# Output of each pair stored by two engines: partitions 0 to 63 from the sync engine, 64 to 127 from ScalarE

## The chip, the cores and the metric

The kernel runs on 8 cores of one Trainium2 chip. Each core computes 4 of the 32 samples, and no core talks to another. The metric is the device time of the slowest core, in microseconds (us).

## The reference, cut to what matters

The input x has 32 samples of 56 rows of 128 numbers; a context of 1500 rows of 128 numbers goes with each sample. Four residual blocks follow one another:

```
x = x + gated cross attention of layernorm(x) with the context
x = x + mixture of 8 experts (2 chosen) and a shared expert, of layernorm(x)
x = x + masked cross attention of layernorm(x) with the context
x = x + mixture of 8 experts (2 chosen) and a gated shared expert, of layernorm(x)
return x
```

What is stored is the last x, 56 rows of 128 float32 numbers a sample.

## The kernel before, in words

A core's four samples are two **pairs**. In each pair one sample lies on partitions 0 to 55 and the other on partitions 64 to 119, so that a tile of a pair has 128 partitions (PAIR is 128, HALF is 64) by 128 float32 numbers (D). The output tile `x_out` is 128 partitions by 2 pairs by 128 numbers; the output in memory, `d["out"]`, has the same order.

The order of the work is written out by hand in `STEPS` (lines 71 to 95). Each engine has its own program: it walks this list and emits its part of each step. TensorE makes the products into PSUM, ScalarE copies and applies activations, VectorE does the rest, GpSimd a few small things, and the sync engine (SP) issues every load at the start of its program (lines 479 to 508) and the two stores at its end (lines 510 to 513). ScalarE issues one DMA, a load of one row of 1 KB, at line 806, ahead of all its other work.

The end of the list is the last expert layer. TensorE makes the down projections (`dn`), and VectorE adds them to x, one `comb` step after another. Each `comb` of pair s increments `comb_done[s]` (line 1163). The last one of each pair writes `x_out` and not `x` (line 1156, issued as a plain addition at line 1159). In the list `comb:1,4,0` ends pair 0 and `comb:1,4,1`, the very last step, ends pair 1. ScalarE's last step of the list is the activation of the tile `1,5`, several steps ahead of that.

SP waits until `comb_done[s]` has its full count, stores the whole tile of the pair as one DMA of 128 rows of 512 bytes (64 KB), does the same for the other pair, and waits for the semaphore `stored` (16 for each DMA). Behind the programs of all engines stands one closing exchange of semaphores, in which each engine drains (`DRAIN`) and waits for the others; the trace puts it on line 229, where the block ends.

Of the kernel before, what the change touches and what calls it, by code (L numbers as in the profile page):

```python
# [15 lines left out]
HALF = 64  # L16
PAIR = 2 * HALF
PAIRS = SAMPLES // 2
# [129 lines left out]
def emptying(kind, *at):  # L148
# [13 lines left out]
COMBS = [[[step for step in SCHEDULE if step[0] == "comb" and step[1] == layer and step[3] == s] for s in range(PAIRS)]  # L162
         for layer in range(2)]
# [3 lines left out]
def due(*step):  # L167
    return DUE[step]
# [59 lines left out]
def build(nc, d):  # L228
    with ExitStack() as ctx:
        def sb(name, shape, dt=F32):  # L230
            return ctx.enter_context(nc.sbuf_tensor(name, shape, dt))

        def sem(name):
            return ctx.enter_context(nc.semaphore(name))
# [51 lines left out]
        x_out = sb("x_out", [128, PAIRS, D])  # L286
# [67 lines left out]
        stored = sem("stored")  # L354
# [23 lines left out]
        comb_done = [sem(f"comb_done{s}") for s in range(PAIRS)]  # L378
# [4 lines left out]
        def filled(name):  # L383
            return AT[name] + 1
# [76 lines left out]
        @block.sync  # L461
        def _(sp):
            def load_rows(s, half, c):

                first = BR * (2 * s + half) - SHIFT[s]
                some = slice(4 * c * D, 4 * (c + 1) * D)
                sp.dma_start(rows[:, s, half, 4 * c:4 * c + 4, :].rearrange("p j e -> p (j e)"),  # L467
                             rows_dram[first:first + 128, some]).then_inc(rows_loaded[s][half][c], 16)

            def load_up0(part):  # L470
                some = slice(128 * UP0_PARTS[part][0], 128 * UP0_PARTS[part][-1] + 128)
                sp.dma_start(up[0][:, :, some], d["up0"][:, :, some]).then_inc(up_in[0][part], 16)

            def load_cols(s, c):
                some = slice(c * CHUNK, (c + 1) * CHUNK)
                sp.dma_start(cols[:, s].rearrange("p h j r -> p h (j r)")[:, :, some], cols_dram[s][:, :, some]  # L476
                             ).then_inc(cols_loaded[s, c], 16)

            sp.dma_start(x_in[:, :, :], d["x"]).then_inc(x_loaded, 16)
            sp.dma_start(first_w[:, :], d["first_w"]).then_inc(first_in, 16)  # L480
            for half in range(2):
                load_rows(0, half, 1)
            sp.dma_start(second_w[:, 0:2 * D + 1], d["second_w"][:, D - 1:3 * D]).then_inc(second_in, 16)  # L483
            load_rows(0, 1, 0)
            load_rows(0, 0, 0)
            load_rows(0, 1, 2)
            load_rows(0, 0, 2)
            sp.dma_start(selT[:, :], d["selT"]).then_inc(sel_loaded, 16)  # L488
            sp.dma_start(second_w[:, 2 * D + 1:], d["second_w"][:, 3 * D:D - 1 + sum(LOADED.values())]).then_inc(values_in, 16)  # L489
            load_cols(1, 2)  # L490
            load_cols(1, 1)
            load_cols(1, 0)
            load_rows(1, 1, 1)
            load_rows(1, 0, 1)
            load_rows(1, 1, 2)
            sp.dma_start(mask_u8[:, :], d["mask"]).then_inc(mask_in, 16)
            load_rows(1, 0, 0)
            sp.dma_start(third_w[:, :], d["third_w"]).then_inc(third_in, 16)
            load_rows(1, 0, 2)
            load_rows(1, 1, 0)  # L500
            load_up0(2)
            load_up0(0)
            sp.dma_start(down[0][:, :, :], d["down0"]).then_inc(down_in[0], 16)
            load_up0(1)
            some = slice(GATED_TILES[0], GATED_TILES[-1] + 1)
            sp.dma_start(spread[:, some, :], d["spread1"][:, some, :]).then_inc(spread_in, 16)
            sp.dma_start(down[1][:, :, :], d["down1"]).then_inc(down_in[1], 16)
            sp.dma_start(up[1][:, :, :], d["up1"]).then_inc(up_in[1][0], 16)

            for s in range(PAIRS):  # L510
                sp.wait_ge(comb_done[s], len(COMBS[0][s]) + len(COMBS[1][s]))
                sp.dma_start(d["out"][:, s, :], x_out[:, s, :]).then_inc(stored, 16)
            sp.wait_ge(stored, 16 * PAIRS)

        @block.gpsimd
        def _(pool):
# [285 lines left out]
        @block.scalar  # L802
        def _(act):
            rows_first = 2 * D + sum(LOADED.values()) - 2
            await_once(act, zeroed, 3)
            act.dma_start(bias_rows[0:1, :], d["second_w"][0:1, rows_first:rows_first + sum(BIAS_ROWS.values())]
                          ).then_inc(bias_rows_in, 16)

            def copy(name, out):
                act.wait_ge(ring_filled, filled(name))  # L810
                act.copy(out, ring(name)[0:out.shape[0], 0:out.shape[1]]).then_inc(emptied(name), 1)  # L811

            for kind, *at in SCHEDULE:
                name = fill_of(kind, *at)
                if kind == "fuse" and at != [1]:
                    copy(name, {0: fused[:, :], 2: A1[:, :], 3: everywhere[:, 0:2 * D]}[at[0]])
                elif kind == "qs":
                    act.wait_ge(ring_filled, filled(name))
                    act.activation(qsT[:, :, :, 0:S].rearrange("p k h q -> p (k h) q"), by_sample(ring(name)[:, 0:2 * PR]),
                                   ACT.Identity, bias=W["bq_s"]).then_inc(emptied(name), 1)  # L820
                elif kind == "mean":

                    await_once(act, zeroed, 9)
                    act.wait_ge(ring_filled, filled(name))
                    act.activation(meanT[:, :], ring(name)[:, 0:GT], ACT.Identity, bias=share_of_one[:, 0:1]
                                   ).then_inc(emptied(name), 1)
                elif kind == "xnT":
                    copy(name, xnT[:, columns(span(*at[1:]))])
                elif kind == "exp":
                    layer, s, c = at  # L830
                    act.wait_ge(max_done, due("top", layer, s))
                    act.activation(chunk_of_prob(s, c), chunk_of_prob(s, c), ACT.Exp,  # L832
                                   bias=top[:, s:s + 1], accum_out=total[:, s, c:c + 1]
                                   ).then_inc(exp_done, 1)
                elif kind == "s2exp":
                    act.wait_ge(s2_sub, 1)
                    act.activation(s2[:, :, :], s2[:, :, :], ACT.Exp).then_inc(s2_exp, 1)
                elif kind == "p2":
                    copy(name, p2T[:, :])
                elif kind == "flip":  # L840
                    s, half, c = at
                    act.wait_ge(ring_filled, filled(name))
                    act.copy(cols[:, s, half, 4 * c:4 * c + 4, :], keys(ring(name), s)).then_inc(emptied(name), 1)
                elif kind == "turn":
                    layer, s, c = at
                    copy(name, pT[:, s, 4 * c:4 * c + 4, :].rearrange("p j t -> p (j t)"))
                elif kind == "on":
                    copy(name, onT[:, columns(span(at[1]))])
                elif kind == "qw":
                    copy(name, qk[:, columns(span(*at))])  # L850
                elif kind == "gate":

                    act.wait_ge(ring_filled, filled(name))
                    act.activation(gate[:, at[0], :], ring(name)[:, 0:D], ACT.Tanh, scale=0.5).then_inc(emptied(name), 1)
                elif kind == "lg":
                    layer, *pair = at
                    some = lg[:, span(*pair), 0:E + layer]
                    act.wait_ge(lg_sub, due(kind, *at))
                    act.activation(some, some, ACT.Exp).then_inc(lg_exp, 1)
                elif kind == "tile":  # L860
                    layer, t, *pair = at
                    M, n = tile_rows(layer, t), width(span(*pair))
                    act.wait_ge(ring_filled, filled(name))
                    z, out = ring(name)[0:M, 0:n], sg[0:M, AT[name] % RING, 0:n]
                    if (kind, *at) in BY_TANH:
                        act.activation(out, z, ACT.Tanh, scale=0.5).then_inc(silu_done, 1)
                    else:
                        act.activation(out, z, ACT.Silu).then_inc(silu_done, 1)  # L868

        @block.vector  # L870
        def _(dve):
# [403 lines left out]
```

## Time and profile before

| what | value |
|---|---|
| runs of before | 85.65, 87.18 and 94.45 us, median 87.18 |
| time of the profiled execution | 84.84 us |
| its span on the slowest core | 83.1 us (82.4 to 83.1 over the cores) |
| granted TensorE clock | 1.0 of full speed on all cores (0.999 on core 4) |
| TensorE matmul busy | 78.1 us (94%), 952 instructions |
| VectorE busy | 56.4 us (68%), 208 instructions |
| ScalarE busy | 43.0 us (52%), 106 instructions |
| GpSimd busy | 8.6 us (10%), 30 instructions |
| DMA of the core | 5212 packets, 11.22 MB |

The span goes from the first to the last instruction of a core; the time of the execution is 1.7 us longer. Busy times are of the slowest core. Issuing a DMA is not counted as busy: such an instruction stands in the trace under the queue of its engine (SPq for the sync engine, ACTq for ScalarE), and "landing" is the time from the start of the issue until the DMA's semaphore has its full count.

### The profile page before, as it was taken

How to read it: one execution, taken by the hardware profiler on the slowest of the kernel's cores; microseconds unless marked ns; L12 is line 12 of the kernel's file. 1: busy time of each engine (PE TensorE's matmuls, PEld its weight loads, DVE VectorE, ACT ScalarE, POOL GpSimd, SP SyncE). 2: the span in 40 equal slices, each digit the busy share in tenths (PEclk: the TensorE clock that was granted, in tenths of full speed). 3: DMA queues.
4: the chain of work that ended last, by engine and by line, in shares of the span. 5: the costliest groups of instructions: out<-in, count | busy, mean ns of one | idle time of the engine just before them, and what ended most of it. 6: DMA issues, size and time to landing. Idle time of an engine off the chain costs nothing.

```text
span 83.1 us, 2435 instructions; the slowest of 8 cores (82.4 to 83.1 us)
## 1 busy us (share of the span) xinstructions
PE 78.1 (94%) x952; PEld 64.3 (77%) x952; DVE 56.4 (68%) x208; ACT 43.0 (52%) x106; POOL 8.6 (10%) x30
## 2 busy tenths in 40 slices
PE   4999999999998999899999989999989999999980
PEld 4999573756987968699999532898969987889970
DVE  0342765779599835869999795945436679999920
ACT  0605261877496136897424058888239887434000
POOL 6650000000060020200002002000202000000000
DMA  0899999999999999985000000000000000000011
GB/s 14 143 232 265 312 276 302 340 318 308 328 314 336 331 273 335 313 305 234 21 0 8 0 0 4 0 8 0 0 0 0 8 0 0 0 8 0 0 32 32
DMA packets 5212, 11.22 MB, mean 135 GB/s; under 512 B 497, under 2 KB 2674, under 8 KB 5074
## 3 DMA queue, kind: packets, MB, share of 16 engines
q1 hardware_dynamic: 5200, 11.08, 44.1%
q8 instruction: 7, 0.11, 0.5%
q14 instruction: 3, 0.02, 0.1%
q10 hardware_dynamic: 2, 0.00, 0.0%
HBM read 10.95 MB, written 0.13 MB: 133 GB/s over the span
## 4 chain that ended last, share of the span: by engine, by line
PE 65%; DMA 14%; SPq 11%; DVE 4%; issue 2%; ACT 1%; DVEq 0%
PE ps L557 37%; DMA mask_u<-in_mask 14%; PE ps L603 10%; PE ps L586 6%; PE ps L566 6%; SPq L467 5%; PE ps L619 3%; SPq L476 3%; DVE any_col L978 2%; PE ps L554 1%; DVE on L1039 1%; SPq L488 1%; SPq L489 1%; SPq L483 1%; SPq L480 0%
## 5 line engine op out<-in xcount | busy, mean ns | idle before, releaser
L557 PE MATMUL ps<-xnT,up 128*64 128x112 f32 (+1 forms) x240 | 18.4, 297 | 0.0
L557 PEld LDWEIGHTS ps<-xnT,up 128*64 128x64 f32 x240 | 14.5, 137 | 1.7
L868 ACT ACTIVATE sg<-ps 128x112 f32<-128x112 f32 (+2 forms) x33 | 9.1, 299 | 8.0 <-PE ps L557 7.4
L557 PE MATMUL ps<-down,hu 128*64 128x128 f32 (+1 forms) x192 | 12.5, 273 | 0.0
L586 PE MATMUL ps<-cols,qk 128*64 128x500 f32 x48 | 12.0, 594 | 0.4 <-ACT qk L811 0.4
L557 PEld LDWEIGHTS ps<-down,hu 128*64 128x64 f32 (+1 forms) x192 | 10.9, 137 | 0.6 <-DVE x L1161 0.5
L603 PE MATMUL ps<-rows,pT 125*64 125x128 f32 (+1 forms) x192 | 11.4, 273 | 0.0
L603 PEld LDWEIGHTS ps<-rows,pT 125*64 125x64 f32 (+1 forms) x192 | 10.6, 137 | 0.7 <-issue 0.7
L1134 DVE SCALAR_TENSOR_TENSOR hu<-sg,ps 128x112 f32<-128x112 f32 (+2 forms) x36 | 10.0, 302 | 0.5
L832 ACT ACTIVATE prob<-prob,top 128x500 f32<-128x500 f32 x12 | 8.5, 707 | 2.4 <-DVE top L1014 2.4
L1161 DVE SCALAR_TENSOR_TENSOR x<-ps,gates,x 128x128 f32<-128x128 f32 x26 | 8.8, 346 | 0.5
L542 POOL TENSOR_TENSOR rstd<-mv,minus_half 128x1 f32<-128x1 f32 x8 | 4.4, 551 | 37.6 <-DVE mv L912 37.6
L566 PEld LDWEIGHTS ps<-ident,prob 128*128 128x128 f32 x48 | 5.2, 141 | 2.1 <-ACT prob L832 1.3
L566 PE MATMUL ps<-ident,prob 128*128 128x128 f32 x48 | 6.6, 278 | 0.0
L811 ACT COPY pT<-ps 128x512 f32<-128x512 f32 x9 | 5.1, 587 | 1.2 <-PE ps L566 1.0
L586 PEld LDWEIGHTS ps<-cols,qk 128*64 128x64 f32 x48 | 2.9, 136 | 3.0 <-issue 2.3
L643 PE MATMUL ps<-ones 128*128 128x128 f32 x18 | 4.2, 430 | 1.0 <-POOL minus_half L518 1.0
L868 ACT ACT_TABLE_LOAD x4 | 5.1, 1283 | 0.1
L811 ACT COPY xnT<-ps 128x128 f32<-128x128 f32 x8 | 2.1, 267 | 5.7 <-PE ps L557 5.3
L643 PEld LDWEIGHTS ps<-ones 128*128 128x128 f32 x18 | 3.9, 330 | 1.0 <-POOL minus_half L518 1.0
L1009 DVE CUSTOM_DVE_ANT_0 prob<-ps,penalty,fac 128x500 f32<-128x500 f32 x6 | 4.2, 735 | 0.6 <-PE ps L586 0.3
L1009 DVE CUSTOM_DVE_ANT_1 prob<-ps,qb 128x500 f32<-128x500 f32 x6 | 4.0, 678 | 0.8 <-DVE s L949 0.4
(154 smaller groups left out, 102.5 us busy)
## 6 DMA issues: line engine op xcount, KB each, us to landing
rows<-in_ctx SPq DMA_DIRECT2D x12, 256.0 KB, 8.4
up<-in_up SPq DMA_DIRECT2D x1, 1760.0 KB, 19.6
cols<-in_ctxT SPq DMA_DIRECT2D x3, 500.0 KB, 9.7
down<-in_down SPq DMA_DIRECT2D x1, 896.0 KB, 14.2
down<-in_down SPq DMA_DIRECT2D x1, 640.0 KB, 13.4
up<-in_up SPq DMA_DIRECT2D x1, 640.0 KB, 14.7
up<-in_up SPq DMA_DIRECT2D x1, 384.0 KB, 12.8
second_w<-in_second_w SPq DMA_DIRECT2D x1, 258.5 KB, 7.2
```

What stands on the lines that cost most here:

```text
L542: pool.tensor_tensor(rstd[:, sl], mv[:, sl, 1], minus_half[:, sl], ALU.pow).then_inc(rstd_done, 1)
L557: mm = pe.matmul(out[some, :], lhs[:, some], rhs, start=start, stop=stop)
L566: return pe.transpose(out, tile, W["ident"][0:n, 0:n])
L586: mm = pe.matmul(ring(name)[HALF * half:HALF * half + HALF, 0:CHUNK], qk[:, s * PAIR + HALF * half:s * PAIR + HALF * half + HALF], cols[:, ...
L603: mm = pe.matmul(bank[HALF * half:HALF * half + HALF, :], pT[real_rows(s), s, j, HALF * half:HALF * half + HALF], rows[real_rows(s), s, ha ...
L643: mm = pe.matmul(ring(name)[:, 0:128], ones[:, :], ones[:, :], start=True, stop=True)
L811: act.copy(out, ring(name)[0:out.shape[0], 0:out.shape[1]]).then_inc(emptied(name), 1)
L832: act.activation(chunk_of_prob(s, c), chunk_of_prob(s, c), ACT.Exp, bias=top[:, s:s + 1], accum_out=total[:, s, c:c + 1]).then_inc(exp_don ...
L868: act.activation(out, z, ACT.Silu).then_inc(silu_done, 1)
L1009: dve.tensor_tensor_reduce(chunk_of_prob(s, c), scores, less, scale, LOWEST, ALU.add, ALU.max, tops[:, s, c:c + 1]).then_inc(emptied(name), 1)
L1134: dve.scalar_tensor_tensor(out=hidden(M, t, sl), in0=by_sample(silu), scalar=scale, in1=by_sample(ring(name)[0:M, n:2 * n]), op0=ALU.mult, ...
L1161: ins = dve.scalar_tensor_tensor(out=out[:, s, :], in0=term, scalar=gates[:, s, column:column + 1], in1=x[:, s, :], op0=ALU.mult, op1=ALU.add)
```

## The change

The store of a pair is cut into two DMAs by partitions. SP stores partitions 0 to 63 and ScalarE partitions 64 to 127, 64 rows of 512 bytes (32 KB) each. ScalarE's part stands behind all its steps of the list. Both engines wait for the same count of `comb_done[s]` ahead of each store, and both wait for all four DMAs on `stored` (64) at their end. Nothing else is touched.

```
--- before.py
+++ after.py
@@ -509,8 +509,8 @@
 
             for s in range(PAIRS):
                 sp.wait_ge(comb_done[s], len(COMBS[0][s]) + len(COMBS[1][s]))
-                sp.dma_start(d["out"][:, s, :], x_out[:, s, :]).then_inc(stored, 16)
-            sp.wait_ge(stored, 16 * PAIRS)
+                sp.dma_start(d["out"][0:HALF, s, :], x_out[0:HALF, s, :]).then_inc(stored, 16)
+            sp.wait_ge(stored, 16 * 2 * PAIRS)
 
         @block.gpsimd
         def _(pool):
@@ -866,6 +866,11 @@
                         act.activation(out, z, ACT.Tanh, scale=0.5).then_inc(silu_done, 1)
                     else:
                         act.activation(out, z, ACT.Silu).then_inc(silu_done, 1)
+
+            for s in range(PAIRS):
+                act.wait_ge(comb_done[s], len(COMBS[0][s]) + len(COMBS[1][s]))
+                act.dma_start(d["out"][HALF:PAIR, s, :], x_out[HALF:PAIR, s, :]).then_inc(stored, 16)
+            act.wait_ge(stored, 16 * 2 * PAIRS)
 
         @block.vector
         def _(dve):
```

## Rows read from the trace of the kernel before

**Rows 1.** Spans of the cores: span and granted clock, the longest and the shortest core.
```profile
core 1: 83.1 us, clock 1.000
...
core 5: 82.4 us, clock 1.000
```

**Rows 2.** Timeline of 79 to 84 us: start, length, engine, line, what.
```profile
79.31 0.29 DVE L1159 TENSOR_TENSOR x_out<-ps,x 128x128 f32<-128x128 f32 x1 [0.40 <-PE ps L557]
79.63 1.87 SPq L512 DMA_DIRECT2D out<-x_out  x2
80.84 0.29 DVE L1159 TENSOR_TENSOR x_out<-ps,x 128x128 f32<-128x128 f32 x1 [1.24 <-PE ps L557]
```

**Rows 3.** Chain that ended last, 76 to 84 us: start, length, what.
```profile
75.90 4.84 PE ps L557 x86
...
80.84 0.29 DVE x_out L1159
```

**Rows 4.** Waits of SP's queue: us in total, times, longest.
```profile
SPq L512 <- DVE x_out L1159: 58.2, 2, 57.0
SPq L229 <- DMA out<-x_out: 1.2, 1, 1.2
```

**Rows 5.** The two stores, line 512: issue in ns (min/median/max), landing.
```profile
L512 SPq DMA_DIRECT2D out<-x_out x2: 338/343/348, 79.6 to 81.2; - x2
...
DMA to landing us min/median/max: 1.6/1.6/1.6
```

**Rows 6.** The closing exchange, line 229: ns min/median/max, first and last start.
```profile
L229 POOLq EVENT_SEMAPHORE  x2: 17/17/17, 82.9 to 83.0; - x2
...
L229 ACTq DRAIN  x1: 387/387/387, 76.3 to 76.3; - x1
...
L229 SPq COMPARE_BRANCH  x1: 33/33/33, 82.7 to 82.7; - x1
L229 SPq DRAIN  x1: 7/7/7, 82.9 to 82.9; - x1
L229 SPq EVENT_SEMAPHORE  x1: 17/17/17, 83.1 to 83.1; - x1
```

**Rows 7.** DMA view of 81.16 to 83.16 us, in 40 slices of 0.05 us.
```profile
DMA  0000000000000000377984310000000000000000
GB/s 0 0 0 0 0 0 0 0 0 0 0 0 0 0 0 10 82 215 246 266 256 103 92 41 0 0 0 0 0 0 0 0 0 0 0 0 0 0 0 0
DMA packets 144, 0.07 MB, mean 33 GB/s; under 512 B 16, under 2 KB 144, under 8 KB 144
...
q1 hardware_dynamic: 144, 0.07, 11.5%
```

**Rows 8.** Timeline of ScalarE, 70 to 84 us: its last instruction.
```profile
76.33 0.36 ACT L868 ACTIVATE sg<-ps 128x224 f32<-128x224 f32 x1 [0.60 <-PE ps L557]
```

**Rows 9.** Timeline of 1.6 to 2.7 us: ScalarE's one issue beside SP's.
```profile
1.69 0.48 ACTq L806 DMA_DIRECT2D bias_rows<-in_second_w  x1
...
1.70 0.90 SPq L467 DMA_DIRECT2D rows<-in_ctx  x2
```

**Rows 10.** Line 467, its first issue alone and all its 12: ns min/median/max.
```profile
L467 SPq DMA_DIRECT2D rows<-in_ctx x1: 422/422/422, 1.7 to 1.7; - x1
...
L467 SPq DMA_DIRECT2D rows<-in_ctx x12: 422/534/745, 1.7 to 13.5; - x12
```

**Rows 11.** DMA view of 3.2 to 3.4 us: packets by queue; q10 is ScalarE's.
```profile
q1 hardware_dynamic: 9, 0.01, 117.4%
q10 hardware_dynamic: 1, 0.00, 2.9%
```

**Rows 12.** DMA view of 0.5 to 2.0 us, in 40 slices of 0.0375 us.
```profile
DMA  0000000000000000000000000000000000112789
```

**Rows 13.** Line 479, SP's first load (128 rows of 1 KB): issue, landing.
```profile
L479 SPq DMA_DIRECT2D x_in<-in_x x1: 383/383/383, 0.8 to 0.8; - x1
...
DMA to landing us min/median/max: 2.5/2.5/2.5
```

## The prediction

> **What bounds the kernel now.** I read the spans of the cores first: they lie between 82.4 and 83.1 us at full clock [rows 1], so no core or die stands out and the slowest can stand for all. The profiled execution took 84.84 us, 1.7 us more than its span of 83.1. It is the fastest of the four times shown; the three plain runs have their median at 87.18 us. All sums below are made against 84.84.
>
> Then I read the chain that ended last. TensorE's down projections hold it from 75.90 us for 4.84 us, and VectorE's last addition ends it at 80.84 + 0.29 = 81.13 us [rows 3]. The change touches nothing on that chain: it puts no instruction on TensorE or VectorE. What it can touch is what stands behind the chain, 83.1 - 81.13 = 1.97 us, and the chain view doesn't show that. So I put it together from four other views:
>
> - The timeline: SP's last issue starts 0.03 us after the addition, at 81.16 (79.63 + 1.87 is the end of the second issue, 81.50, less its 0.34) [rows 2, 5].
> - The issue takes 0.34 us, and the store lands 1.6 us after the issue began, at 82.76; SP waits 1.2 us for it [rows 4, 5].
> - Inside these 1.6 us the DMA view shows when bytes move: the first slices that are not empty begin some 0.75 us behind 81.16, and the last ends at about 82.36. The data takes 0.45 us of the 1.6, and about 0.4 us pass between the last packet and the landing [rows 7].
> - SP then branches at 82.7, drains at 82.9, and the exchange with GpSimd closes at 83.1 [rows 6]: some 0.35 us.
>
> In a line: 0.03 wake-up + 0.34 issue + 0.41 until bytes move + 0.45 bytes + 0.4 confirmation + 0.35 close = 1.98, which is the tail of 1.97. The other store, of pair 0, is issued at 79.63 and lands at 81.2, when SP has just begun on the second [rows 2, 5]. It is hidden.
>
> **The change part by part.**
>
> *Taken off SP.* Two issues of 128 rows become two of 64. For the issue of 64 rows the trace has no row. Were the time by the row, it would halve, 0.34 to 0.17, a gain of 0.17. The nearest rows speak against this: a load of 128 rows of twice the length takes 0.38 [rows 13], and one single row takes 0.48 on ScalarE [rows 9]. Issue time hardly follows the size. I take 0.
>
> *Put on ScalarE.* Two waits, two issues and the last wait. Its last activation ends at 76.33 + 0.36 = 76.69 [rows 8], 2.9 us ahead of the first `x_out` (done at 79.60). Nothing is queued behind the waits except the closing exchange, and nobody waits for ScalarE there, so the two waits cost 0. The issue for pair 0 lies in 79.63 to 81.16, room of 1.53 us for 0.34 to 0.48. If that cover were gone the second issue would slip by the excess only. The issue for pair 1 is on the path. It is worth SP's 0.34 or ScalarE's own 0.48 [rows 5, 9]; its nearest row by engine is the 0.48, so I take it: the ScalarE half is issued 0.14 us later than the whole was. Call it +0.1, since part of 0.48 may belong to the one-row form.
>
> *Bytes.* Now 144 packets (128 of 512 bytes and 16 small ones) fill 11.5% of 16 engines in 2.0 us: 3.7 us, or 0.026 us a packet [rows 7]. Nine packets an engine are 0.23 us, against the 0.45 seen. If the rest is the pace at which one queue is fed, two queues side by side could bring 0.45 down to 0.23: a gain of 0.22 at most. If it isn't, the same 128 rows move in the same time and 16 small packets come on top: 0. I take 0, as the cuts don't lower the number of bytes. The gain end of the whole edit is then 0.17 + 0.22, about -0.4 us.
>
> *ScalarE's queue.* Its single DMA before is a poor witness for latency: issued at 1.69, its first packet comes between 3.2 and 3.4 [rows 9, 11], 1.5 to 1.7 us later. SP's first load needs about 1.0 (0.79 to about 1.78) [rows 12, 13], and the store at the end 0.75 [rows 7]. At 3.2 us SP's loads crowd the DMA engines, which at 81 us are empty, so I take SP's 0.75. The loss end is 1.67 - 0.75 = +0.9 us, with the longer issue in it.
>
> *Closing.* ScalarE drains and branches at 76.3 now, in nobody's way [rows 6], and it will do so at the end. Its 387 ns of drain there lie over the last activation; with nothing in flight I price it like SP's 7 ns. SP's and ScalarE's branches run side by side: 0. Bounds: 0 to +0.39, the whole drain.
>
> The Trainium skill, "SBUF — State Buffer", section "Can I just issue two DMAs to hit both halves?", says that two concurrent DMAs on partitions 0 and 64 gave 6% over one. On the 0.45 us of bytes that would be an estimate of 0.03 us gained, and the sum would be +0.07 in place of +0.1.
>
> **Sum.** 0 - 0 + 0.1 + 0 + 0 = +0.1 us: 84.84 becomes 84.9 us, span 83.2. The ends are 84.4 and 85.7, a drain of 0.39 and a late queue not being added up since either is a far end.
>
> **The rivals.**
>
> *A. One issue waits for the other.* SP and ScalarE are released by the same addition and ask at the same moment. If only one can make descriptors at a time, the second half starts one issue later: +0.34 us, and with ScalarE's longer issue +0.48; 85.2 to 85.3 us. For it: both want the same service at the same instant. Against it: at 1.69 and 1.70 us the two engines issued side by side, and SP's issue beside it took 422 ns, the shortest of 12 on that line [rows 9, 10]. Only ScalarE's 0.48 may hold a wait. Chance 0.18. The Trainium skill has such a lock: "Perfetto Trace Analysis", section "DMA Instruction — HWDGE (DVE, Sync)", says the generator is locked for exclusive use while it makes descriptors. By that rule 422 ns is hard to understand unless ScalarE was the one who waited.
>
> *B. ScalarE's queue is late*, by the +0.9 worked out above: 85.7 us, 1.1% slower. For it the 1.5 to 1.7 us at the start; against it the crowd there. Chance 0.07.
>
> *C. Slower: stores land one after another.* If a store must land before the next one may move, four landings of 1.6 us line up from 79.63 and end at 86.0, where the second now ends at 82.76: +3.3 us, 88.1 us, 3.9% slower. It decides from 1.7 us on, which is one more landing on the path. Nothing now shows two stores in flight, as the first lands when the second is issued; that is for it. Against it, loads of line 467 are issued some 0.45 us apart [rows 9] and overlap. Chance 0.04.
>
> *D. Faster by over 2%.* That wants 1.7 of the tail's 1.97 us, while the cut can reach only issue and bytes, 0.8 together. No mechanism reaches it; it stays as what I don't see. It would give 83.1 us or less. Chance 0.03.
>
> *E. It doesn't do what it says:* ScalarE might reach its store late, and SP's half be the only one on time. With ScalarE done at 76.69 this has little room; the time stays 84.8 to 85.2. Chance 0.02.
>
> **How the numbers follow.** My forecast, both halves side by side and nothing gained, has 0.66. Within 2% (1.7 us, about what a measurement of this kernel can tell from no change) lie the forecast, A, B and E: 0.66 + 0.18 + 0.07 + 0.02 = 0.93. Slower is C, 0.04; faster is D, 0.03.
>
> For the time itself I don't take 84.9, as plain runs of before read higher than the profiled one: 85.65, 87.18, 94.45. The middle of the two lower is 86.4 us, and 0.1 more or less doesn't show in it; I predict 86.5. The low end is the profiled 84.84 less the gain end 0.4, 84.4. The high end is the median 87.18 plus the loss end 0.9, 88.1, which is also where C comes out; since these runs scatter upward I round it to 89.0.
>
> **What would show it.** In the changed kernel: (1) the same chain, ending with the addition at about 81.1 us; (2) two issues at 81.16, SP's of about 0.34, ScalarE's of up to 0.48; if ScalarE's or SP's is near 0.7 to 0.8 instead, A holds; (3) 256 packets of 512 bytes in the two stores as before, but 64 small ones in place of 32, half of them on q10; bytes over within about 0.45 us; a first packet of q10 0.8 us or more behind that of q1 is B; (4) all landed by 82.9, and the close at 83.2. I would be wrong if SP's last wait grew from 1.2 us to over 2.5, or if the addition itself came later, for which I see no cause.

## The result

The change makes the kernel slower, by little: the ratio of after to before is 1.0072, 95% interval 1.0043 to 1.0100, some 0.6 us. By the 2% bound this is no change, but it is clear of noise. The plain times need one remark: half of the eight runs of after fell into a state of the chip in which some cores get a lower clock (0.84 to 0.90 of full speed), so that the median of the eight is 89.56 us, while the other four lie at 86.01 to 86.39 us; the ratio leaves such runs out.

The profiled execution of after took 86.39 us with a span of 84.7 us. Its timeline from 79 us on, on the slowest core (start, length, engine, line, what):

```profile
80.32 0.29 DVE L1164 TENSOR_TENSOR x_out<-ps,x 128x128 f32<-128x128 f32 x1 [0.40 <-PE ps L557]
80.64 2.04 SPq L512 DMA_DIRECT2D out<-x_out  x2
80.64 2.01 ACTq L872 DMA_DIRECT2D out<-x_out  x2
81.85 0.29 DVE L1164 TENSOR_TENSOR x_out<-ps,x 128x128 f32<-128x128 f32 x1 [1.24 <-PE ps L557]
```

The last addition ends at 82.14 us here and at 81.13 before [rows 2, 3]. This 1.0 us isn't the change's. It comes from the load phase. The chain of this core holds one row that the chain of before doesn't have (start, length, what):

```profile
17.26 16.90 DMA up<-in_up
```

The chain waits here for expert weights until 17.26 + 16.90 = 34.16 us, and the change doesn't touch their load. The same wait also occurs before, on core 4:

```profile
16.75 16.35 DMA up<-in_up
```

It ends there at 33.10, and that core ends its last addition at 81.08: both 1.06 us earlier than here. The other cores of the execution of after end their last addition at 80.48 to 81.71. So I measure from the last addition on: before, 83.1 - 81.13 = 1.97 us; after, 84.7 - 82.14 = 2.5 us. Taken from the start of pair 1's issue to the end of the span, which can be read on all eight cores, it is 1.94 to 1.96 us before and 2.43 to 2.50 after. I call this the **tail**. It grew by 0.5 us on every core, which is nearly all of the 0.6.

Where in the tail? First the two stores of SP and the two of ScalarE (issue in ns, min/median/max, and landing):

```profile
L512 SPq DMA_DIRECT2D out<-x_out x2: 511/530/548, 80.6 to 82.2; - x2
...
DMA to landing us min/median/max: 1.8/1.9/1.9
```

```profile
L872 ACTq DMA_DIRECT2D out<-x_out x2: 479/513/547, 80.6 to 82.2; - x2
...
DMA to landing us min/median/max: 2.1/2.1/2.1
```

On the path, which is pair 1, half the rows took SP 0.51 us to issue and ScalarE 0.48, not 0.34 [rows 5] (pair 0's took 0.55 each), and the later half landed after 2.1 us, not 1.6. All four stores count on one semaphore, so the two landings can't be given to their engines; the packets can. The DMA view from the issue on, 82.17 to 84.17 us in slices of 0.05 us, answers to [rows 7]:

```profile
DMA  3000000000000000000000247862357941000000
DMA packets 176, 0.07 MB, mean 35 GB/s; under 512 B 38, under 2 KB 176, under 8 KB 176
...
q10 hardware_dynamic: 96, 0.04, 8.9%
q1 hardware_dynamic: 80, 0.03, 7.9%
```

(The first slice still holds the end of pair 0's store.) There are two humps, one for each queue, and ScalarE's is the first. From 1.05 to 1.40 us after the issue only its queue, q10, moves bytes; from 1.45 to 1.80 only SP's, q1:

```profile
q10 hardware_dynamic: 76, 0.03, 44.1%
```

```profile
q1 hardware_dynamic: 75, 0.03, 41.2%
```

Before, bytes began to move at slice 16, 0.8 us behind the issue. Now even the first hump begins at slice 22, 1.1 us, and the second has its top at slice 31; its last packet ends 1.75 us after the issue. On all eight cores the last packet ends at 1.64 to 1.75 us, where before it was 1.19 to 1.23. From there to the close little changed, 0.75 to 0.80 us after and 0.73 to 0.76 before: the branch of either engine is 33 to 38 ns and ScalarE drains in 8.

```profile
L229 SPq COMPARE_BRANCH  x1: 33/33/33, 84.3 to 84.3; - x1
L229 ACTq COMPARE_BRANCH  x1: 38/38/38, 84.3 to 84.3; - x1
L229 SPq DRAIN  x1: 7/7/7, 84.4 to 84.4; - x1
L229 ACTq DRAIN  x1: 8/8/8, 84.4 to 84.4; - x1
```

So there are two things to explain: why the first hump is late, and why there is a second.

### The profile page after: what moved, and what is told of

Its sections match the earlier page's. It is cut to its first block, busy times and chain, and to the rows that moved or that the text cites. A ratio compares the mean times of both kernels' runs of the same rounds, so it can differ in the third digit from the quotient of the medians.

```text
span 84.7 us, 2438 instructions; the slowest of 8 cores (82.9 to 84.7 us)
## 1 busy us (share of the span) xinstructions
PE 77.9 (92%) x952; PEld 63.6 (75%) x952; DVE 56.7 (67%) x208; ACT 42.9 (51%) x106; POOL 8.6 (10%) x30
## 4 chain that ended last, share of the span: by engine, by line
PE 54%; DMA 20%; SPq 18%; issue 2%; ACT 1%; DVE 1%; DVEq 0%
PE ps L557 34%; DMA up<-in_up 20%; SPq L467 8%; PE ps L603 6%; PE ps L586 6%; PE ps L566 4%; PE ps L619 3%; SPq L476 3%; SPq L472 2%; SPq L498 1%; SPq L488 1%; SPq L489 1%; SPq L503 1%; SPq L496 1%; SPq L483 1%
```

## The experiments

Three theories. **1**: SP and ScalarE are served in turn, and this is the whole loss. **2**: a store of 64 rows is slow by itself. **3**: ScalarE is a slow issuer. "Tail" below is the one defined above, over those cores of the profiled execution whose granted clock was 0.99 or more; the expectations count it from the end of the last addition, which is 0.02 to 0.03 us more.

### Each half alone

```
 # e3_sp_half_only: the change without ScalarE's five lines
+            sp.wait_ge(stored, 16 * PAIRS)
 # e4_act_half_only: the change without SP's four lines
+            act.wait_ge(stored, 16 * PAIRS)
```

> Only partitions 0 to 63 are stored, by SP; the other half of the output is left out. Theory 1: alone the half costs no more than the whole, issue 0.25 to 0.34 us, tail 1.8 to 2.0 us. Theory 2: issue 0.5 us, first packets 1.0 us or more after the issue, tail 2.1 to 2.3.

> Only partitions 64 to 127 are stored, by ScalarE; the other half of the output is left out. Theory 1: issue 0.25 to 0.34 us, tail 1.8 to 2.0 us. Theory 2: as with SP's half alone, 0.5 us and 2.1 to 2.3. Theory 3: slower than SP's half alone by 0.14 us or more.

SP's half alone, half the bytes and nobody beside it (line 512 on the slowest core; then the queue's share in 2.0 us from the last issue on):

```profile
L512 SPq DMA_DIRECT2D out<-x_out x2: 511/529/547, 79.7 to 81.2; - x2
...
DMA to landing us min/median/max: 1.8/1.9/1.9
```

```profile
DMA  0000000000000000000000035884100000000000
DMA packets 80, 0.03 MB, mean 16 GB/s; under 512 B 16, under 2 KB 80, under 8 KB 80
...
q1 hardware_dynamic: 80, 0.03, 7.9%
```

The issues are those of SP in the change, to the nanosecond almost, and bytes move from slice 23 on. The tail is 2.22 to 2.24 us, 0.28 longer than with the whole tile stored. ScalarE's half alone, on core 4:

```profile
L868 ACTq DMA_DIRECT2D out<-x_out x2: 473/498/523, 79.5 to 81.0; - x2
```

Its issues take 0.47 and 0.52 us, its tail 2.20 to 2.21. Theory 1 said 0.34 us or less. It can't be the whole: the late first hump is there with one engine. Theory 2 is right in size. Theory 3 expected ScalarE to be slower than SP; it is a little quicker.

### The whole tile from ScalarE

```
-            (SP's four lines)
+                act.dma_start(d["out"][:, s, :], x_out[:, s, :]).then_inc(stored, 16)
```

> The whole tile of each pair is stored by ScalarE in one DMA; SP stores nothing. Theories 1 and 2: tail 1.97 us as before, issue 0.34 us, time within 0.1 us of before. Theory 3, ScalarE is the slow issuer: issue about 0.48 us and first packet over 1.0 us after the issue, tail 2.3 to 2.5, 0.3 to 0.5 us over before.

On core 5 of its profile, at a granted clock of 1.0, the issues, and the DMA view from the last issue on:

```profile
L868 ACTq DMA_DIRECT2D out<-x_out x2: 339/360/381, 79.6 to 81.2; - x2
...
DMA to landing us min/median/max: 1.6/1.6/1.6
```

```profile
DMA  0000000000000000268984210000000000000000
```

On the path it issues in 0.34 us and its bytes move from slice 16 on, as SP's do. The tail is 1.97 to 2.14 us: four of the six cores have 1.97 or 1.98, the other two 2.05 and 2.14, where the last packet is not later but the landing is. No ratio of times can be given for this run. Theory 3 falls by the issue and the first packet.

### Both halves from SP

```
+                sp.dma_start(d["out"][HALF:PAIR, s, :], x_out[HALF:PAIR, s, :]).then_inc(stored, 16)
-            (ScalarE's five lines)
```

> Both halves of each pair are issued by SP, one behind the other; ScalarE stores nothing. The tail (end of the last addition to end of span) is 1.97 us before and 2.52 us with the change. Theory 1, one shared service makes the descriptors of SP and ScalarE in turn: an SP issue with nobody beside it is 0.34 us or less, the second half comes one issue later, tail 2.2 to 2.4, time 0.3 to 0.4 us over before. Theory 2, a DMA of 64 partitions is itself slow to issue (0.5 us each whoever asks): two in a row are 1.0 us, tail 2.7 or more, 0.7 us or more over before. Theory 3, ScalarE is the slow issuer: as theory 1, tail 2.3, and SP's issues at 0.34.

On core 5 of its profile, at a granted clock of 1.0, the last pair's two issues:

```profile
81.08 0.47 SPq L512 DMA_DIRECT2D out<-x_out  x1
81.58 0.58 SPq L513 DMA_DIRECT2D out<-x_out  x1
```

They take 1.05 us together, and the tail is 2.8 us, 0.85 over before: theory 2's "1.0 us, tail 2.7 or more". So a second engine does help the cut form, by 0.3 to 0.4 us. It helps against a loss that the cut made. No ratio of times can be given for this run either.

### What is slow about 64 rows

SP alone stores a part of the output, one shape for pair 0 and one for pair 1. The rest of the output is left out.

```
+                rows_of, cols_of = slice(0, [32, 96][s]), slice(0, D)                      # e6
+                rows_of, cols_of = [slice(0, PAIR, 2), slice(32, 96)][s], slice(0, D)      # e7
+                rows_of, cols_of = slice(0, [PAIR, HALF][s]), slice(0, HALF)               # e8
+                rows_of = slice(0, [48, 80][s])                                            # e10
+                rows_of = slice(0, [56, 120][s])                                           # e11
+                sp.dma_start(d["out"][rows_of, s, cols_of], x_out[rows_of, s, cols_of]).then_inc(stored, 16)
 (e10 and e11: with : in place of cols_of)
```

> Only part of the output is stored, by SP alone: partitions 0 to 31 of pair 0 and 0 to 95 of pair 1. If only a full set of 128 partitions is cheap to issue: both issues at 0.45 to 0.55 us. If issue time falls as rows are added: 32 rows over 0.55 us, 96 rows near 0.4. If it is a cost of half the ports: 32 rows 0.5, 96 rows (which reach both halves of the partitions) 0.34 to 0.4.

> Only half of the output is stored, by SP alone: pair 0 the 64 even partitions, pair 1 partitions 32 to 95. If the number of rows sets the cost: 0.51 us issue for both and first packets 1.1 us after it. If the place does: the even partitions (spread over all 128) issue in 0.34 us with packets of about 28 ns as the whole tile has them, partitions 32 to 95 somewhere between.

> Only part of the output is stored, by SP alone, in rows of 256 bytes: all 128 partitions of pair 0, partitions 0 to 63 of pair 1. If the bytes of a DMA set the cost (32 KB and 16 KB here): both at 0.5 us or more. If the partitions do: 0.34 us for the 128, 0.51 us for the 64.

> Only part of the output is stored, by SP alone: partitions 0 to 47 of pair 0 and 0 to 79 of pair 1. If 64 rows alone are slow: both issues 0.34 to 0.36 us. If counts between 32 and 96 are slow: both 0.5 us or more.

> Only part of the output is stored, by SP alone: partitions 0 to 55 of pair 0 (the 56 rows of one sample) and 0 to 119 of pair 1. Neither is a multiple of 16, so fewer DMA engines may share the work. If only 64 rows are slow to issue: 0.34 to 0.36 us. If whatever falls short of the plain form is slow, as ScalarE's single row at the start (0.48 us): 0.45 us or more for both.

The issue line of each, in this order (min/median/max of the two stores):

```profile
L513 SPq DMA_DIRECT2D out<-x_out x2: 343/345/347, 79.5 to 81.0; - x2
```

```profile
L513 SPq DMA_DIRECT2D out<-x_out x2: 553/578/602, 79.5 to 81.0; - x2
```

```profile
L513 SPq DMA_DIRECT2D out<-x_out x2: 351/450/548, 79.5 to 81.0; - x2
```

```profile
L513 SPq DMA_DIRECT2D out<-x_out x2: 344/345/346, 79.7 to 81.2; - x2
```

```profile
L513 SPq DMA_DIRECT2D out<-x_out x2: 357/379/401, 79.4 to 80.9; - x2
```

The stores with a tail in the table were pair 1's, the others pair 0's; partitions 0 to 63 and all 128 were measured in both places.

| rows of a store | issue, ns | tail where it was pair 1's, us |
|---|---|---|
| 32 | 347 | |
| 48 | 346 | |
| 56 | 401 | |
| 64, partitions 0 to 63 | 511 (pair 1), 547 (pair 0) | 2.23 |
| 64, the same in rows of 256 bytes | 548 | 2.20 |
| 64, partitions 32 to 95 | 602 | 2.27 |
| 64, the even partitions | 553 | |
| 80 | 344 | 1.92 |
| 96 | 343 | 1.94 |
| 120 | 357 | 2.02 |
| 128, rows of 512 or 256 bytes | 338 to 352 | 1.95 (512 bytes) |

Of the counts tried, 64 is the slow one: the six counts of 32, 48, 80, 96, 120 and 128 take 0.34 to 0.36 us, and 56 takes 0.40, in between. Counts nearer to 64 on either side weren't tried. Halving the bytes of the 64 rows or moving them to other partitions doesn't make them fast; next to 0.51 us in the same place of pair 1 it adds 0.04 and 0.09. None of the three ideas in the expectation for 32 and 96 rows held, as both were fast. The later ideas that the place of the partitions or the bytes of a DMA make it slow are refuted too. "Only 64" held for 48, 80 and 120 rows, and not fully for 56. The place does matter for the packets: for partitions 0 to 63 (above) 80 packets fill 7.9% of 16 engines in 2.0 us, and for the even partitions, as for partitions 32 to 95, on the slowest core of that run, only

```profile
q1 hardware_dynamic: 80, 0.03, 6.1%
```

that is 0.032 us a packet against 0.024. The Trainium skill, "SBUF — State Buffer", section "Door 1: The DMA port swizzle (why `[64,N]` ≈ `[32,N]`)", has partitions 0 to 63 on half of the ports; the slower packets agree with that. But the even partitions, with the quicker packets, issue in 0.55 us all the same, so the ports are not what makes 64 rows slow to issue. Why 64 is slow I can't tell: its packets are the expected number (64 and 16 small ones), and nothing in a trace shows what the issuing engine does in that time. That stays open.

### The same two engines without the 64 rows

```
+                rows_of, cols_of = slice(0, PAIR), slice(0, HALF)      # e5, SP
+                rows_of, cols_of = slice(0, PAIR), slice(HALF, D)      # e5, ScalarE
+                rows_of = slice(0, 96)                                 # e9, SP
+                rows_of = slice(96, PAIR)                              # e9, ScalarE
```

> SP stores columns 0 to 63 and ScalarE columns 64 to 127 of all 128 partitions: the same two engines at the same instant and the same 32 KB each, in rows of 256 bytes. Theory 2 (a DMA of 64 partitions is itself slow, alone it had a tail 0.26 us longer than the whole tile): each issue 0.34 us; what is left over the tail of 1.97 us is what two engines cost each other, 0.2 to 0.3 us; time 0.2 to 0.3 us over before. Theory 1 (the two engines served in turn is the whole loss): tail 2.4 to 2.5 us as with the change, issues about 0.5.

> SP stores partitions 0 to 95 and ScalarE partitions 96 to 127 of each pair: the change with its cut at 96. Theory 2, sharpened (64 rows are slow to issue, 32 and 96 are not): issues 0.34 and up to 0.38 us as with the cut by columns, tail (end of the last addition to end of span) 2.1 to 2.2 us against 1.97 before and 2.52 with the cut at 64; time 0.1 to 0.2 us over before. Theory 1 (two engines served in turn is the loss): tail 2.4 us or more.

The cut by columns, SP's line and ScalarE's, and the DMA view from the last issue on:

```profile
L513 SPq DMA_DIRECT2D out<-x_out x2: 343/348/352, 79.8 to 81.3; - x2
...
DMA to landing us min/median/max: 1.5/1.5/1.5
```

```profile
L874 ACTq DMA_DIRECT2D out<-x_out x2: 373/384/396, 79.8 to 81.3; - x2
...
DMA to landing us min/median/max: 1.7/1.7/1.7
```

```profile
DMA  0000000000000000279999632000000000000000
```

One hump now, beginning at slice 16 as before. The first half has landed by 1.5 us, a little sooner than the whole tile, and the second 0.2 us later. ScalarE's issue began at the same instant as SP's and takes 0.03 us longer; its first packet comes 0.10 us behind SP's and then the two run side by side. The tail is 2.11 to 2.15 us and the ratio 1.0016 (0.9986 to 1.0047), no difference that this can measure, where 0.2 to 0.3 us was expected.

How little of this is bytes shows in the 0.1 us that begins 1.2 us after the last issue, here and in the kernel before (its core 1):

```profile
q10 hardware_dynamic: 13, 0.00, 12.4%
```

```profile
q1 hardware_dynamic: 1, 0.00, 0.6%
```

The last packet ends at 1.28 us here and at 1.22 before, 0.06 later. The landing is at 1.73 and at 1.56 us, 0.17 later. So 0.11 us of the loss lies between the last packet and the landing.

The cut at 96 rows, on its core 5:

```profile
L513 SPq DMA_DIRECT2D out<-x_out x2: 346/348/349, 79.5 to 81.1; - x2
...
L874 ACTq DMA_DIRECT2D out<-x_out x2: 373/382/391, 79.5 to 81.1; - x2
```

Its landings are at 1.6 and 1.8 to 1.9 us, the tail is 2.19 to 2.26 us, the ratio 1.0037 (1.0013 to 1.0062). Theory 2 holds in kind: the loss is halved when the cut is moved from 64 to 96. Its numbers were a bit too good: 0.3 us over before, where 0.1 to 0.2 was expected. What is left in both is the price of a second DMA at the same time. The smaller part of it is bytes (0.06 us by columns, 0.09 at 96 rows), the larger part the wait from the last packet to the last count of the semaphore (0.11 and 0.18 us more than before). Both kernels count 32 times on `stored` for a pair where before counts 16 times; whether that or something else makes the landing late, no run here shows.

### Pair 0

```
+                rows_of = slice(0, [HALF, PAIR][s])          # SP: pair 0 half, pair 1 whole
+            act.dma_start(d["out"][HALF:PAIR, 0, :], x_out[HALF:PAIR, 0, :]).then_inc(stored, 16)
```

> Pair 0 is stored in halves by SP and ScalarE as in the change, pair 1 whole by SP as before. Its issue comes 1.53 us ahead of pair 1's. All theories: hidden; tail 1.97 to 2.1 us, time within 0.1 us of before. Were it over 0.2 us slower, the cut of pair 0 would have a part in the loss.

```profile
79.47 1.88 SPq L513 DMA_DIRECT2D out<-x_out  x2
79.48 0.55 ACTq L872 DMA_DIRECT2D out<-x_out  x1
```

SP's issue for pair 0 takes 0.55 us too, well inside the 1.53 us until pair 1, whose own issue is back at 0.35. Ratio 0.9978 (0.9938 to 1.0017), tail 1.97 to 2.10 us. Pair 0's cut costs nothing that shows.

### The account

All in us after the start of pair 1's issue, over the cores of each profile, from the trace's packets and semaphore counts:

| kernel | last packet ends | last landing | tail | more than before |
|---|---|---|---|---|
| before | 1.19 to 1.23 | 1.54 to 1.57 | 1.95 | |
| 64 rows, SP alone (e3) | 1.47 to 1.50 | 1.83 to 1.84 | 2.23 | 0.28 |
| two engines, 128 rows each (e5) | 1.26 to 1.28 | 1.71 to 1.75 | 2.13 | 0.18 |
| two engines, 96 and 32 rows (e9) | 1.28 to 1.30 | 1.79 to 1.86 | 2.23 | 0.28 |
| both: the change | 1.64 to 1.75 | 2.02 to 2.10 | 2.43 to 2.50 | 0.48 to 0.55 |

The first two parts add up to 0.46 us, nearly what the change lost, but the second isn't made of the same thing in both. In the change, what comes on top of 64 rows alone (0.20 to 0.27 us) is bytes almost entirely: SP's first packet comes at 1.25 to 1.43 us, where it came at 1.10 to 1.17 with SP alone, behind ScalarE's, which begins at 1.08 to 1.15.

No version beats the kernel before. Storing only 96 or 80 rows of pair 1, which leaves part of the output out, still has a tail of 1.90 to 1.95 us: of the 1.95 these cuts take 0.05 at most.

## Why the prediction was wrong

**The bound and the place.** Right. The chain ends with the last addition and the change acts in the tail behind it. The parts of the tail that were put together for before are the ones that moved.

**"Taken off SP: I take 0."** This is the step that failed. I reasoned that issue time hardly follows the size, with a bound of 0.17 on the side of a gain and none on the side of a loss. The size indeed hardly matters from 32 to 128 rows (0.34 to 0.36 us, but for 56), but 64 rows are a slow case: 0.51 us alone, not 0.34, and packets that begin 1.1 us after the start of the issue and not 0.8. The term measured +0.28 us in the tail, where I had 0. Rows on either side of 64 (1 and 128) can't bound a form that lies off their line.

**"Put on ScalarE: +0.1."** The size of its issue was about right in the change (0.48 us), the reason wrong. I read 0.48 as ScalarE's own price; with the whole tile it issues in 0.34, as SP does. So the 0.48 of the single row [rows 9] isn't ScalarE's price either; what made it isn't shown. Nor does ScalarE's half end the tail, as I had it: it is issued 0.03 us sooner than SP's and its packets come first.

**"Bytes: I take 0."** Mis-sized. Packet counts are as worked out (320 for the four stores). But in the change SP's bytes come behind ScalarE's, and the last packet is 0.14 to 0.27 us later than with SP's half alone. The confirmation, which I had left as it was, is a term too: with two DMAs of another form it grew by 0.11 and 0.18 us (e5, e9). The gain end, two queues filling 0.45 us side by side, didn't come, nor did the 0.03 us that I had estimated for two DMAs at once; the cut by columns has one hump, which ends 0.06 us later than before.

**Closing and pair 0.** Right: ScalarE's drain took 8 ns at the end, and the issue for pair 0 is hidden.

**The rivals.** A had the nearest number (+0.34 to +0.48) and part of the mechanism, a turn between the two engines. That its number is near is partly luck, as 0.28 us of the 0.5 that the tail grew by is the slow form of 64 rows. I held SP's issue of 0.42 us at 1.70 us [rows 9, 10] against A, and rightly: the issues themselves overlap. Beside each other in the cut by columns SP takes 0.343 us and ScalarE 0.373, and the sign that I gave for A, an issue near 0.7 to 0.8 us, is absent. The turn shows in the packets; where between issue and packet it arises isn't shown. By the exclusive lock that the Trainium skill describes in "Perfetto Trace Analysis", section "DMA Instruction — HWDGE (DVE, Sync)", the second issue would wait for the first; at most 0.03 us of such a wait shows in the issues. A as priced is refuted; a smaller turn, 0.15 to 0.26 us on SP's first packet, is real. B fell: ScalarE's whole tile had its first packet as early as SP's. C fell with every run that had two stores in flight. D and E didn't occur.

**The numbers.** Within 2%, as I gave 0.93 to; but the difference is resolved, some 0.6 us against the 0.1 forecast, six times too small. The range of 84.4 to 89.0 doesn't hold the median of 89.56 either: I built its high end on the median of three runs of before, 87.18, and a loss of 0.9. That four of the eight times lie within 0.5 us of my 86.5 is luck, as 86.5 came from the two lower of those three runs, 85.65 and 87.18, and most runs of before (five of eight) lie at 85.35 to 85.79.

## What to carry to other kernels

Of the 1.95 us behind the last addition here, the bytes of the 64 KB take 0.4; the rest is issue, the wait until bytes move, confirmation and close. Cutting the store in two took nothing off these and put a second DMA beside the first. Whether it pays where bytes are the larger part wasn't tried. And measure the very shape that a cut makes, by itself, before pricing it from its neighbours.

## What I had not expected of the hardware

A store of 64 partitions takes 0.51 to 0.60 us to issue from SP and 0.47 to 0.52 from ScalarE alone, and its first packet comes 0.3 to 0.4 us later than that of a store of 32, 48, 80, 96 or 128 partitions, which all issue in 0.34 to 0.35 us from SP (120 in 0.36, 56 in 0.40). Two in a row on SP took 0.47 and 0.58 us. The cause is unknown.

Two stores issued at the same instant land later than their last packet explains: 0.34 to 0.37 us pass from the last packet to the landing before, 0.45 to 0.49 in the cut by columns and 0.50 to 0.57 in the cut at 96 rows, on all eight cores of each. A single store reached such times only on some cores (up to 0.53 with the whole tile from ScalarE). The cause is unknown too.
